# Channel mixes unrolled, with the mix of neighbouring tokens moved into scaled weights, and token sums made where a layer's input is written

## The diff under test

Three edits.

First, the channel mix. The mix of neighbouring tokens is a weighted sum of two columns of hT, with weights that depend on the channel, so it can be put into the weight matrices: w_now is w times mu, w_prev is w times (1 - mu), by rows. PE then makes each of k and r as two products accumulated in one bank, one on hT from column 0 and one on hT from column 1. The tiles diff and mix and POOL's work are gone; k and r take twice the products. The loop is written out for 16 sequences, and each engine's program is set in another order: PE does k and r of b, the turning of b + 2, then y of b - 1; DVE normalises b + 3 and then adds b - 1. PE turns the first two sequences ahead of the wait for the weights. ACT runs a sigmoid on a tile of one column first.

Second, the sums of tokens (`bn_stats`) for layers 0, 2, 3 and 4 are made in the stage that writes X: in `load_x` after each transfer, in `mixture` after a sequence's add, in `window_attention` after a tile's add. `halves` becomes a tile of the whole program, and `layernorm_stats` leaves its loop out for these four layers.

Third, the last channel mix writes X out itself, two sequences at a time; `store_x` is not run.

```diff
+def token_sums(vector, X, halves, tiles):
+    for t in range(TPS):
+        vector.bn_stats(halves[:, tiles, :][:, t, :], X[:, tiles, :][:, t, :])
...
 def load_x
+            for b in range(B):
+                dve.wait_ge(loaded[b // 4], 16)
+                token_sums(nc.vector, X, halves, slice(b * TPS, (b + 1) * TPS))
...
 def layernorm_stats
+            if not summed:
+                with dve.Fori(0, B // 4) as i:
...
 def mixture
                     place_of(b + 2, n)
+                    dve.wait_ge(added, b + 3)
+                    token_sums(v, X, halves, bass.ds(b * TPS, TPS))
...
 def channel_mix
+            if out is not None:
+                for b in range(0, B, 2):
+                    sp.wait_ge(added, b + 2)
+                    sp.dma_start(out[b:b + 2].rearrange("b (t p) c -> p (b t) c", p=P),
+                                 X[:, b * TPS:(b + 2) * TPS, :]).then_inc(stored, 16)
...
-                    nc.gpsimd.tensor_tensor(diff[:, n, :], hT[:, n, 1:1 + T], hT[:, n, 0:T], ALU.subtract)\
...
+                nc.tensor.matmul(k_bank[:, n, :], w_prev[:, 0, :], hT[:, n, 0:T], start=True, stop=False)
+                nc.tensor.matmul(k_bank[:, n, :], w_now[:, 0, :], hT[:, n, 1:1 + T], start=False, stop=True)\
+                  .then_inc(k_done, 1)
...
+                for t in range(TPS):
+                    nc.tensor.matmul(r_bank[:, n, t * P:(t + 1) * P], hT[:, n, t * P:(t + 1) * P],
+                                     w_prev[:, 1, :], start=True, stop=False)
+                    last = nc.tensor.matmul(r_bank[:, n, t * P:(t + 1) * P], hT[:, n, 1 + t * P:1 + (t + 1) * P],
+                                            w_now[:, 1, :], start=False, stop=True)
...
+            turn(0)
+            turn(1)
+            pe.wait_ge(loaded, LOADED)
+            pe.wait_ge(scaled, 1)
+            for b in range(B):
+                project(b)
+                if b + 2 < B:
+                    turn(b + 2)
+                if b:
+                    values(b - 1)
+            values(B - 1)
...
-                    for j in range(2):
-                        last = nc.vector.scalar_tensor_tensor(mix[:, n, j, :], diff[:, n, :], mu[:, j:j + 1],
-                                                              hT[:, n, 0:T], ALU.mult, ALU.add)
...
+            for j, n in enumerate("kr"):
+                nc.vector.tensor_scalar(w_now[:, j, :], w[n][:, :], mu[:, j:j + 1], None, ALU.mult)
+                last = nc.vector.tensor_scalar(w_prev[:, j, :], w[n][:, :], mu_prev[:, j:j + 1], None, ALU.mult)
+            last.then_inc(scaled, 1)
+            normalise(2)
+            for b in range(B):
+                if b + 3 < B:
+                    normalise(b + 3)
+                if b:
+                    add(b - 1)
+            add(B - 1)
...
 def window_attention
+                def sums_of_rows(k, t):
+                    bank, n = bank_of(b, "OUT", k, t), b.at(TPS, TPS * k + t)
+                    dve.wait_ge(misc_free[bank], turns_before(b, "OUT", k, t) + 1)
+                    v.bn_stats(tile_of(halves, n), tile_of(X, n))
...
                     if reduce_of is not None:
                         maxima(*reduce_of, 0)
+                    if out_of is not None:
+                        sums_of_rows(*out_of)
                     if sum_of is not None:
                         normalise(*sum_of, 0)
```

More of the change, by code:

```diff
@@ L105, in _ @@
         def _(dve):
[L107 to L112, removed]
+            if not summed:
+                with dve.Fori(0, B // 4) as i:
+                    tiles, to = X[:, bass.ds(i * (4 * TPS), 4 * TPS), :], halves[:, bass.ds(i * (4 * TPS), 4 * TPS), :]
+                    for t in range(4 * TPS):
+                        last = nc.vector.bn_stats(to[:, t, :], tiles[:, t, :])
+                    last.then_inc(s_halves, 1)
+                dve.wait_ge(s_halves, B // 4)
             for t in range(NT):
@@ L1174, in _, with turn @@
             nc.gpsimd.memset(hT[:, :, 0:1], 0.0).then_inc(made, 1)
[L1175 to L1181, removed]
-                    nc.gpsimd.tensor_tensor(diff[:, n, :], hT[:, n, 1:1 + T], hT[:, n, 0:T], ALU.subtract)\
-                      .then_inc(diff_ready, 1)
+            nc.gpsimd.memset(one[:, :], 1.0).then_inc(made, 1)
         @block.tensor
         def _(pe):
[L1187 to L1191, removed]
+            def turn(b):
+                n = b % 2
+                pe.wait_ge(hn_ready, b + 1)
+                if b >= 2:
+                    pe.wait_ge(hT_ready, b - 1)
                 for t in range(TPS):
@@ new lines, in values @@
+            def values(b):
+                n = b % 2
+                pe.wait_ge(squares_ready, b + 1)
+                if b >= 2:
+                    pe.wait_ge(product_ready, b - 1)
+                for t in range(TPS):
+                    last = nc.tensor.matmul(y_bank[:, n, t * P:(t + 1) * P], squared[:, n, t * P:(t + 1) * P],
+                                            w["v"][:, :], start=True, stop=True)
+                last.then_inc(y_done, 1)
+            turn(0)
+            turn(1)
@@ new lines, in _ @@
+            act.wait_ge(made, 2)
+            nc.scalar.activation(one[:, :], one[:, :], ACT.Sigmoid)
+            keep_hT(0)
+            keep_hT(1)
+            for b in range(B):
+                n = b % 2
+                act.wait_ge(k_done, b + 1)
+                nc.scalar.activation(act_k[:, n, :], k_bank[:, n, :], ACT.Relu).then_inc(relu_done, 1)
+                if b >= 2:
+                    act.wait_ge(y_done, b - 1)
+                act.wait_ge(relu_done, b + 1)
+                nc.scalar.activation(squared[:, n, :], act_k[:, n, :], ACT.Square).then_inc(squares_ready, 1)
+                act.wait_ge(r_done, b + 1)
+                if b >= 2:
+                    act.wait_ge(product_ready, b - 1)
+                nc.scalar.activation(gate[:, n, :], r_bank[:, n, :], ACT.Sigmoid).then_inc(gate_ready, 1)
+                if b + 2 < B:
+                    keep_hT(b + 2)
@@ new lines, in add @@
+            def add(b):
+                n = b % 2
+                dve.wait_ge(y_done, b + 1)
+                dve.wait_ge(gate_ready, b + 1)
+                nc.vector.tensor_tensor(product[:, n, :], gate[:, n, :], y_bank[:, n, :], ALU.mult)\
+                  .then_inc(product_ready, 1)
+                dve.wait_ge(product_ready, b + 1)
+                x = X[:, b * TPS:(b + 1) * TPS, :].rearrange("p t c -> p (t c)")
+                nc.vector.tensor_tensor(x, x, product[:, n, :], ALU.add).then_inc(added, 1)
```

135 lines of the change are left out of this document (50 added, 85 removed).

## The computation

```python
x_prev = jnp.concatenate([zeros((B, 1, C)), x[:, :-1, :]], axis=1)
xr = mu_r * x + (1.0 - mu_r) * x_prev
xk = mu_k * x + (1.0 - mu_k) * x_prev
r = sigmoid(einsum('btc,dc->btd', xr, W_r))
k = einsum('btc,dc->btd', xk, W_k)
out = r * einsum('btc,dc->btd', square(relu(k)), W_v)
```

## Where the time went without the edit

| what | us |
| --- | --- |
| median of 3 runs | 5688.43 |
| the profiled execution | 5650.74 |
| its span, first to last instruction | 5649.0 |
| one channel mix stage (layer 5, layer 7) | 144, 146 |
| a stage of layernorm statistics | 19 to 21 |
| the store at the end | 17 |

### One profiled run, no edit

The page is one execution under the profiler, slowest core; times in us unless marked ns, Lnnn a source line. Parts: engine busy times, 40 slices in busy tenths (PEclk is TensorE's granted clock), DMA queues, the critical chain, the costliest instruction groups (busy, mean ns, idle before and its releaser), DMA issues. The chain is left out here.

```text
span 5649.0 us, 187383 instructions
## 1 busy us (share of the span) xinstructions
PE 4205.9 (74%) x73124; PEld 2512.6 (44%) x73126; DVE 3119.3 (55%) x7536; ACT 2358.3 (42%) x4503; POOL 1804.7 (32%) x2618
## 2 busy tenths in 40 slices
PE   3888788539189999994571999999657799995645
PEld 1333333338045555553560233333246688882224
DVE  4555555434356666654333777777456555407864
ACT  0444444225045555541340566666535433214433
POOL 2333333140555555541314222232012233204431
PEclk9798878669599999995785899999867799997767
DMA  2111111211100000001111111111001211260001
GB/s 65 41 44 42 43 39 35 66 50 52 36 2 3 2 2 2 2 2 38 51 53 40 46 41 46 41 44 43 3 4 63 79 44 38 58 199 23 22 13 30
DMA packets 252868, 218.42 MB, mean 39 GB/s; under 512 B 63619, under 2 KB 221252, under 8 KB 252486
## 3 DMA queue, kind: packets, MB, share of 16 engines
q1 hardware_dynamic: 244294, 196.20, 11.3%
q0 software_dynamic: 8192, 16.79, 1.0%
HBM read 139.24 MB, written 73.14 MB: 38 GB/s over the span
## 5 line engine op out<-in xcount | busy, mean ns | idle before, releaser
L691 DVE TENSOR_REDUCE l_M<-l_max_bank 128x1 f32<-128x512 f32 (+3 forms) x2048 | 1100.8, 584 | 683.2 <-PE l_max_bank L494 428.9
L650 ACT ACTIVATE l_probs<-l_exp_bank 128x1024 f32<-128x1024 f32 (+3 forms) x1024 | 876.4, 865 | 784.7 <-PE l_exp_bank L509 750.5
L488 PE MATMUL l_max_bank<-l_KS,l_QS 48*128 48x512 bf16 (+3 forms) x2048 | 644.3, 374 | 214.0 <-DVE l_M L691 153.8
L473 PE MATMUL l_out_bank<-l_probs,l_V 128*32 128x256 f32 (+2 forms) x6144 | 548.3, 437 | 28.3 <-ACT l_heads_out L608 16.5
L509 PE MATMUL l_exp_bank<-l_QS,l_KS 49*128 49x512 bf16 (+3 forms) x2048 | 471.5, 366 | 13.8 <-ACT l_probs L650 13.7
L488 PEld LDWEIGHTS l_max_bank<-l_KS,l_QS 48*128 48x128 bf16 x2048 | 166.0, 96 | 682.9 <-DVE l_M L691 565.2
L390 POOL TENSOR_SCALAR_AFFINE_SELECT l_probs<-l_probs 128x256 f32<-128x256 f32 x512 | 207.0, 408 | 606.1 <-ACT l_probs L650 596.8
L1809 DVE TENSOR_REDUCE l_M<-l_max_bank 128x4 f32<-128x512 f32 x256 | 175.4, 686 | 170.0 <-PE l_max_bank L1628 170.0
L874 POOL DMA_INDIRECT l_back<-main_sorted_out,l_index x128 | 121.9, 952 | 413.3 <-issue 413.3
L431 POOL TENSOR_TENSOR l_qk<-l_qk,l_cos 128x512 f32<-128x512 f32 x32 | 40.6, 1270 | 602.6 <-ACT l_rot L626 602.6
L1469 POOL TENSOR_TENSOR l_rms<-l_rms,l_minus_half 128x20 f32<-128x20 f32 x64 | 226.1, 3532 | 12.4 <-POOL l_rms L1466 12.4
(11 more groups left out here) (417 smaller groups left out, 10348.6 us busy)
## 6 DMA issues: line engine op xcount, KB each, us to landing
l_parts_dram<-l_parts SPq DMA_DIRECT2D x64, 384.0 KB, 2.5
l_fir_band<-in_dr_short_dram SPq DMA_DIRECT2D x16, 1024.0 KB, 5.6
l_fir_band<-in_dr_long_dram SPq DMA_DIRECT2D x16, 1024.0 KB, 8.0
l_QS<-l_parts_dram SPq DMA_DIRECT2D x128, 96.0 KB
l_KS<-l_parts_dram SPq DMA_DIRECT2D x128, 96.0 KB
l_kqv_dram<-l_in_out SPq DMA_DIRECT2D x16, 768.0 KB, 3.5
l_core_ring<-l_kqv_dram SPq DMA_DIRECT2D x48, 256.0 KB, 3.4
l_rows<-main_sorted_in SPq DMA_DIRECT2D x152, 64.0 KB, 1.8
```

What stands on the lines that cost most here:

```text
L473: last = nc.tensor.matmul(out_bank[STRIP * h:STRIP * (h + 1), q0:q1], V[:, par, kb, 4 * j + h, :], probs[:, 2 * kb + h // 2, h % 2, q0:q1] ...
L488: return nc.tensor.matmul(max_bank[:, g, 0:W[t]], QS[64 * g:64 * g + ROWS, to, i, t * P:(t + 1) * P], KS[64 * g:64 * g + ROWS, to, i, 0:W[ ...
L650: nc.scalar.activation(probs[:, n, :, Q0[kb]:T], exp_bank[:, u % 2, :, Q0[kb]:T], ACT.Exp, scale=float(D) ** -0.5).then_inc(exp_done, 1)
L691: nc.vector.reduce_max(M[:, j % 2, col:col + 1], max_bank[:, g, 0:W[t]], AX.X)\
```

## On the chip

New time over old: 0.9695, so faster.

| kernel | median us | runs | of before, 95% interval |
| --- | --- | --- | --- |
| before, same chip | 5686.66 | 5683.7 to 5716.82 (4) | 1 |
| changed | 5514.06 | 5509.71 to 5540.43 (4) | 0.9695 (0.9658 to 0.9733) |

The account below looks back on a forecast made before the run. In the channel mix no engine was full, so a serial chain across engines set the pace. Gains of 117.8 (mixes), 43.8 (token sums) and 12.9 (store) made 174.5, so 5688.43 became 5514 us; range 5470 to 5560 with half the first rival.

Parts of the forecast that it names:

- The chain before: Channel mix before: hT's copy, POOL's subtraction 1.03 us, DVE's mixes 1.41, then k; serial, 8.59 us a sequence.
- One mix, 85.7 us to the last add: Changed channel mix: start 5.25, PE's work 76.2, clock loss 2.65, end 1.6 us.
- The first rival: Channel mix: PE still waits or its clock falls at times; a mix 112.7 us, total 5568 us; chance 0.10.
- the one on shifted columns: k and r products starting one float on read slowly; at quarter speed a mix 253 us, total 5848 us; chance 0.02.
- The rival on loads of weights: Channel mix: PE's weight loads don't overlap products; 3.5 us a sequence more, 56 a mix, total 5626 us; chance 0.01.
- Gain of a mix, 58.9: Each channel mix falls from 144.6 us to 85.7 to its last add; 117.8 for both.
- The store, 12.9: End of the kernel: writing X out during the last mix leaves 5.4 us behind the last add, gaining 12.9.
- The load, 9.3: Load stage: three quarters of the token sums hide behind transfers, 3.1 us stand out of 12.47; gain 9.3.
- The window, 12.2: Window attention: token sums hide in DVE's idle 1.02 us ahead of the reciprocal; gain 12.2 us.
- The mixtures, 11.8 and 11.5, less 1: Two mixtures: sums hide in DVE's 3.76 us wait for gathered rows; gains 11.8 and 11.5 us, less 1 for POOL's issues.
- The sum, 174.5: Whole kernel: mixes 117.8, token sums 43.8 and store 12.9 us, taken from the median 5688.43 to give 5514.

Follow-up runs that it names:

- The half products: Changed kernel with the previous token's part left out, so k and r have one product each: 5482.5 us, mixes 78.7 and 64.2, k starts 3.08 to 3.09 apart.
- the execution of the rows: First profiled execution of the unedited kernel before, from which the prediction read its figures: 5650.74 us, span 5649.0.
- the other execution of before: The kernel before, unedited, profiled once more against its first profiled execution: 5676.06 us, mixtures 468.3 and 468.5.
- The two comparisons: Changed kernel timed twice against the kernel before: 5514.06 us (0.9695), then again in one call with three others, 5528.87 us (0.974).
- the kernel with the mixes on DVE: Changed kernel with unscaled weights, POOL subtracting and DVE mixing one sequence ahead in the new order: 5506.96 us (0.9684), again 5509.05 (0.9705).
- the cross: Changed kernel with k from a mix made by POOL and DVE, r still from scaled weights: 5508.91 us (0.9704), mixes 92.9 and 80.5.

## Looking back

### Why the prediction came out right, step by step

- **The chain before.** This reading was incomplete. It led from the copy over POOL's subtraction and DVE's mixes to k. Between the subtraction and the mixes of the earlier trace rows the same timeline has two more rows:

```profile
5611.90 0.69 DVE L1278 TENSOR_TENSOR l_product<-l_gate,l_y_bank 128x512 f32<-128x512 f32 x1 [4.05 <-PE l_y_bank L1219]
5612.62 0.69 DVE L1282 TENSOR_TENSOR main_X<-main_X,l_product 128x512 f32 x1
```

The subtraction was done at 5612.05, but the mixes began at 5613.23, as DVE's add for the sequence before ended (5613.31). In DVE's queue the mixes stood behind that product and add, and these waited for y. So it went in seven of the sixteen sequences of this mix, with the difference ready 0.8 to 1.2 us early. In eight others the mixes began 0.47 behind the subtraction, and the add ended then too; there ACT had loaded a table ahead of the sigmoid, for which the product waits, and behind the sigmoid in ACT's queue stands the copy that the subtraction needs:

```profile
5601.45 1.28 ACT L1242 ACT_TABLE_LOAD   x1
...
5602.75 0.60 ACT L1242 ACTIVATE l_gate<-l_r_bank 128x512 f32<-128x512 f32 x1
...
5603.45 0.69 DVE L1278 TENSOR_TENSOR l_product<-l_gate,l_y_bank 128x512 f32<-128x512 f32 x1 [4.49 <-ACT l_gate L1242]
```

That PE waited for the mixes was right, and with that the gain. What held the mixes was in the main their place behind the add, which is why a new order alone takes them out of PE's way too.
- **One mix, 85.7 us to the last add.** Measured 85.66 in the first mix, by small errors that cancel. The first k came 5.09 behind the stage's start (5.25). The clock rose at about 4077.5, 4.1 us behind the first k (4.5 expected, 5.3 priced), so 2.1 us were lost and not 2.65. k starts 4.83 apart (4.82). From the last k to the end of the last add passed 7.3 us where the terms make 6.8, since the last two y come back to back and DVE has to add the first of them before the second. The half products show that the pace is PE's own work, and no product with a shifted column was longer. The first rival (PE waits, the clock falls) and the one on shifted columns fall with that. The price of that last rival was wrong besides: only half of the products of k and r begin one column on, so a quarter of the speed would make their 3.47 us 8.7 and not four times as much, a mix 169 and not 253, and the run about 5680, no slower than before. The rival on loads of weights falls too: in the first mix y's eight loads and eight products, of all rows, lie together, and k follows 0.89 behind the first product (at 4108.46), 0.11 each as taken.

```profile
4107.46 0.97 PEld L1230 LDWEIGHTS l_y_bank<-l_w_v,l_squared 128*128 128x128 f32 x8
4107.57 1.06 PE L1230 MATMUL l_y_bank<-l_w_v,l_squared 128*128 128x128 f32 x8
```

- **Gain of a mix, 58.9.** 58.6 against the execution of the rows (165.0 to 106.4), but 55.6 against the other one (162.0). The figure for before came from one execution that was 3 us long in this stage: in the second mix its k starts 8.59 apart, the other's 8.48.
- **The store, 12.9.** 13.2 by the last stage with and without it (105.0 to 91.8). Right.
- **The load, 9.3.** 9.2 (36.6 to 27.4). Right.
- **The window, 12.2.** 1072.0 to 1074.8 in three executions without sums, 1060.4 to 1064.9 in eleven with: 12 on the mean. Right: of the 12.5 that the sums took in their own stage nearly all was gained.
- **The mixtures, 11.8 and 11.5, less 1.** About 7 each, so 14 and not 22. This step failed. It took DVE's idle 3.76 us of one sequence for the cover of all sixteen. That holds in undisturbed sequences; in all executions but that of the rows there are stretches where DVE's sequencer is slow, and there the sums lengthen the loop, by about 5.5 us a mixture.
- **The sum, 174.5.** The stages make 9.2 + 14 + 12 + 2 x 55.6 + 13.2 = 160 against the other execution of before. The two comparisons gave 172.6 (5686.66 to 5514.06) and 150 (5678.81 to 5528.87), one above and one below. So the forecast of 5514 met a median that lay some 13 us on the good side, and the sum was some 15 too large: that the two agree to the microsecond is luck, and what the stages bear out is the size, not the last 15 us. That the median shown was 37.7 above the profiled execution has a likely reason in the stages: the two profiled executions of before are 25 apart, and in them the mixtures differ by 13 each, 14 of the 26 in the loops of gathers.

What the prediction did not ask is which of the ideas in the mix earns the gain. It credited scaled weights and new order together with taking POOL and DVE off the chain. In a loop that is written out, either is enough. From 162 to 165 us for the first mix with the statistics behind it (a loop), the unrolled kernel with scaled weights in the old order has 108, with the old mixes in the new order 96, with both 106. On top of the new order the scaled weights cost 8 to 11 us a mix: they take the mixes off DVE, which bounded that kernel at 4.2 to 4.3 us a sequence, and put 1.75 us more on PE, which then is the bound at 4.83.

Since all of these kernels are written out, what that alone gives was not separated: the old order with the old mixes, written out, was not run. The trace of before shows a part of it. The chain that ended last, over the stretch of the second mix, by line (the view cuts the line off; `ACT L1242` is the sigmoid's table load, `ACT l_gate L1242` the sigmoid):

```profile
by line: PE l_k_bank L1204 20.2%; issue 15.2%; PE l_r_bank L1208 9.9%; DVE l_mix L1270 9.6%; PE l_y_bank L1219 8.7%; DVE l_product L1278 7.7%; PE l_t_bank L1193 6.0%; DVEq L1257 5.2%; ACT L1242 4.4%; ACT l_act_k L1236 2.9%; ACT l_gate L1242
```

The table loads are 4.4% of 146 us, 6.4 us. They go with the loop, whatever becomes of the mixes, so by an estimate from this view some 6 of the 56 us that a mix gained belong to writing it out.

### What to carry to other kernels

A chain across engines can be cut by reordering or by removing a link; price each alone, and after the first look again at which engine is the bound before work is moved onto it. To find the link, look at what stands ahead of an instruction in its own engine's queue, and not only at what made its inputs. A cover that is read from one turn of a loop has to be looked for in all turns and in a second execution, for queues can be slow in stretches. And where whole executions scatter by 1%, comparing stages between barriers settles what medians can't.

### What the runs showed of the hardware

DVE and POOL hold each other up when both work between tiles of the main on-chip memory. Three more places in the timeline of the kernel with the mixes on DVE (the first run of it):

```profile
4088.91 1.04 POOL L1203 TENSOR_TENSOR l_diff<-l_hT 128x512 f32<-128x512 f32 x1 [5.19 <-ACT l_hT L1261]
4089.36 0.69 DVE L1298 TENSOR_TENSOR l_product<-l_gate,l_y_bank 128x512 f32<-128x512 f32 x1 [0.40 <-PE l_y_bank L1238]
...
4114.16 1.90 DVE L1290 TENSOR_SCALAR l_hn<-main_X,main_stats 128x128 f32<-128x128 f32 x4
4114.17 1.04 POOL L1203 TENSOR_TENSOR l_diff<-l_hT 128x512 f32<-128x512 f32 x1 [4.15 <-ACT l_hT L1261]
...
4117.30 1.41 DVE L1313 SCALAR_TENSOR_TENSOR l_mix<-l_diff,l_mu,l_hT 128x512 f32<-128x512 f32 x2
...
4118.19 1.41 POOL L1203 TENSOR_TENSOR l_diff<-l_hT 128x512 f32<-128x512 f32 x1 [2.99 <-ACT l_hT L1261]
```

A DVE instruction that begins within a subtraction ends only behind it: a mix 0.55 us behind, a normalising 0.08, in all eleven cases of each in this run. So two mixes take 2.20 against 1.41 (above), and four normalisings 1.90 against 1.10. The subtraction is held up the other way round. It takes 1.03 to 1.04 us in 25 of 32 cases; in the other seven a DVE instruction between such tiles had begun 0.05 to 0.25 us ahead of it, and it takes 1.09 to 1.57, as at 4118.19. The product with y, which reads the accumulator bank, takes 0.69 beside a subtraction as it does alone. The Trainium skill's page "SBUF — State Buffer", section "SBUF: two separate sides", says that the two engines share a pair of ports under an exclusive lock: of a GpSimd instruction and one of VectorE with two inputs in this memory, or in a mode that uses both ports, the one that starts first holds the pair for the whole instruction and the other is blocked. The trace agrees for the mixes, with the 0.55 behind the subtraction and the 1.41 of a late one, and for the product, which has one input there; a normalising has one too, and no run here shows in which mode it works. It also bears on the cross: there the subtraction lies beside the product, and its mix takes 0.74.

DVE's sequencer has stretches in which a register instruction of 76 ns mostly takes some 700 ns, and up to 1410. They stand in the mixtures, 26 to 44 of them an execution in the loops of gathers, in all thirteen other executions, and nowhere in the execution of the rows. The loops took 89.0 us or more in those thirteen, and 83.4 at most in the execution of the rows. No run here tells why.
